# The edge stage's norm applied by ScalarE with scale and shift, and the stage's work spread over more slots

**Trace summary.** One profiled execution on the slowest core, in us unless ns is written; L12 is line 12 of the kernel. 1 busy time (PEld: TensorE's weight loads), 2 busy tenths in 40 slices (PEclk: granted clock), 3 DMA queues, 4 the chain that ended last, 5 costly groups with the idle time before them and its releaser, 6 DMA issues. The chain is left out here.

```text
span 1484.9 us, 25133 instructions
## 1 busy us (share of the span) xinstructions
PE 1324.0 (89%) x7857; PEld 1179.5 (79%) x7857; DVE 889.7 (60%) x2585; ACT 720.9 (49%) x1335; POOL 268.8 (18%) x318
## 2 busy tenths in 40 slices
PE   5799999999599999989998828777899999999997
PEld 3688888888487987877976827666699999999997
DVE  5813434343447758848747776488466676666664
ACT  2211111111146546446536513421488888888885
POOL 0044242411321000300000042144100101111011
PEclk9999999999779999999999958978999999999999
DMA  6000000000200000000000030000423233233310
GB/s 182 0 29 29 1 28 7 21 0 0 91 1 0 1 0 1 1 0 0 0 0 0 1 108 1 0 1 0 96 65 74 66 78 71 68 70 77 72 47 15
DMA packets 39361, 48.55 MB, mean 33 GB/s; under 512 B 5494, under 2 KB 23420, under 8 KB 39036
## 3 DMA queue, kind: packets, MB, share of 16 engines
q1 hardware_dynamic: 39292, 47.69, 12.7%
HBM read 18.31 MB, written 4.19 MB: 15 GB/s over the span
## 5 line engine op out<-in xcount | busy, mean ns | idle before, releaser
L1861 PEld LDWEIGHTS t_banks<-t_v,t_prob 128*128 128x128 f32 x2048 | 268.2, 192 | 21.4
L1861 PE MATMUL t_banks<-t_v,t_prob 128*128 128x66 f32 x2048 | 256.3, 268 | 0.0
L1747 DVE CUSTOM_DVE_ANT_0 t_masked<-t_banks,t_mask 128x512 f32<-128x512 f32 x256 | 176.3, 690 | 90.2 <-PE t_banks L1831 89.2
L891 ACT ACTIVATE d_gates<-d_banks,d_gate_bias 128x256 f32<-128x256 f32 (+2 forms) x312 | 157.9, 565 | 23.0 <-PE d_banks L98 20.7
L1676 ACT ACTIVATE t_prob<-t_banks 128x512 f32<-128x512 f32 x256 | 152.7, 596 | 18.0 <-PE t_banks L1848 14.3
L1681 ACT COPY t_banks<-t_mask_t 128x512 f32<-128x512 f32 x256 | 151.1, 590 | 9.2 <-PE t_banks L1904 1.1
L96 PE MATMUL d_banks<-d_h_split,d_wih_split 128*128 128x256 f32 (+2 forms) x312 | 107.3, 344 | 33.4 <-DVE d_h_split L946 27.0
L1848 PE MATMUL t_banks<-t_stack 98*128 98x512 f32 x256 | 117.2, 458 | 0.0
L98 PE MATMUL d_banks<-d_h_split,d_wih_split 128*128 128x256 f32 (+2 forms) x312 | 104.9, 336 | 0.0
L97 PE MATMUL d_banks<-d_h_split,d_wih_split 128*128 128x256 f32 (+2 forms) x312 | 104.8, 336 | 0.0
L1831 PE MATMUL t_banks<-t_stack 96*128 96x512 f32 x256 | 101.6, 399 | 0.0
(11 more groups left out here) (353 smaller groups left out, 3324.0 us busy)
## 6 DMA issues: line engine op xcount, KB each, us to landing
t_stack<-t_qk SPq DMA_DIRECT2D x192, 128.0 KB, 2.4
x_all<-in_x SPq DMA_DIRECT2D x16, 256.0 KB, 5.5
xt<-in_xT SPq DMA_DIRECT2D x16, 256.0 KB, 2.6
out<-x_all SPq DMA_DIRECT2D x16, 256.0 KB, 2.3
s_adjt<-in_adjT SPq DMA_DIRECT2D x1, 1024.0 KB, 5.2
s_adj<-in_adj SPq DMA_DIRECT2D x1, 1024.0 KB, 7.9
d_at<-in_adjT SPq DMA_DIRECT2D x1, 1024.0 KB, 5.4
d_wih<-in_WihT SPq DMA_DIRECT2D x1, 1024.0 KB, 4.9
```

The source lines that it names most:

```text
L891: act.activation(gates[:, k % 2, GATE[gate], 0:columns(k)], ps[:, n % RING, 0:columns(k)], ACT.Tanh, bias=gate_b[:, p - 1, GATE[gate]:GATE ...
L1747: dve.tensor_tensor_reduce(masked[:, t % 2], ps[:, S + t % 2], mask[:, c], 1.0, -BIG, ALU.add, ALU.min, low[:, m % 4, c:c + 1]).then_inc(m ...
L1861: last = pe.matmul(ps[:, O + m % 2, 2 * q * (DH + 1):2 * (q + 1) * (DH + 1)], prob[:, m % 4, c, q * P:(q + 1) * P], v_w[:, j, c, two:two + ...
```

**Timings so far.**

| | before |
|---|---|
| time, median of 3 runs | 1491.53 us (1486.86 to 1492.6) |
| the profiled execution's own time | 1486.77 us |
| its span in the profile | 1484.9 us |
| mean granted TensorE clock | 0.948 |
| TensorE matmul busy | 1324.0 us, 89% |
| VectorE busy | 889.7 us, 60% |
| ScalarE busy | 720.9 us, 49% |
| GpSimd busy | 268.8 us, 18% |

**Computes.**

```python
def _layernorm(x, axis=-1, eps=1e-05):
    m = jnp.mean(x, axis=axis, keepdims=True)
    v = jnp.var(x, axis=axis, keepdims=True)
    return (x - m) / jnp.sqrt(v + eps)

# third layer: x is (16, 512, 128), 256 edges, 4 heads
    ...
    attn = ex / denom[src]
    Vt = Xv[:, dst].transpose(1, 0, 2, 3)
    Y = jax.ops.segment_sum(attn[..., None] * Vt, src, num_segments=n)
    Y = Y.transpose(1, 0, 2, 3).reshape(bt, n, d)
    return Y @ W_out.T
...
x = _layernorm(x + _L0_gnn_ref(...))
x = _layernorm(x + _L1_gnn_ref(...))
x = _layernorm(x + _L2_gnn_ref(...))   # the edge stage
x = _layernorm(x + _L3_gnn_ref(...))
```

**Modification.** The norm of the edge stage is applied by ScalarE. VectorE computes shift = -mean * rstd for each of the four row blocks, and ScalarE writes rstd * sum + shift. The steps of a batch are moved apart: the lags now go up to six, so that seven slots are open at once. The product buffer y_av and the norm's buffers are four deep instead of two, and the order of VectorE's steps within a slot is changed to statistics, shift, first residual, second residual. The helper that lays out the slots is changed so that lags above four are possible; it then unrolls two groups of four batches ahead of the loop instead of one.

```diff
--- before.py
+++ after.py
@@ -72,18 +72,21 @@
 
 def staggered(eng, stages):
 
-
-
-    def slots(g, ts, first, final):
+    longest = max(lag for lag, _ in stages)
+    peel = 1 if longest <= GB else 2
+
+    def slots(g, ts):
         for t in ts:
             for lag, do in stages:
-                if not (first and t < lag) and not (final and t - lag >= GB):
-                    do(g, t - lag)
-
-    slots(0, range(GB), True, False)
-    with eng.Fori(1, NG) as g:
-        slots(g, range(GB), False, False)
-    slots(NG - 1, range(GB, GB + max(lag for lag, _ in stages)), False, True)
+                n = t - lag
+                if not (isinstance(g, int) and not 0 <= g * GB + n < BATCH):
+                    do(g, n)
+
+    for g in range(peel):
+        slots(g, range(GB))
+    with eng.Fori(peel, NG) as g:
+        slots(g, range(GB))
+    slots(NG - 1, range(GB, GB + longest))
 
 
 def f(ap):
@@ -110,10 +113,12 @@
         self.mean_var = sb("mean_var", [P, slots, C, 2])
         self.var_eps = sb("var_eps", [P, slots, C])
         self.rstd = sb("rstd", [P, slots, C])
+        self.shift = sb("shift", [P, slots, C])
         self.power = sb("power", [P, C])
         c = lambda n: Count(ctx.enter_context(nc.semaphore(f"{name}_{n}")), per, aside)
         self.summed, self.counted, self.averaged = c("summed"), c("counted"), c("averaged")
         self.eps_added, self.rooted, self.normed = c("eps_added"), c("rooted"), c("normed")
+        self.shifted = c("shifted")
 
     def dve_stats(self, dve, g, n, rows=None):
 
@@ -151,8 +156,27 @@
                                      self.rstd[:, k, c:c + 1], ALU.subtract, ALU.mult)
         last.then_inc(self.normed.sem, 1)
 
-    def start_dve(self, dve):
-        credit(dve, self.summed, self.counted, self.averaged, self.normed)
+    def dve_shift(self, dve, g, n):
+
+        k = n % self.slots
+        wait(dve, self.rooted, g, n)
+        dve.scalar_tensor_tensor(self.shift[:, k, :], self.mean_var[:, k, :, 0], -1.0, self.rstd[:, k, :],
+                                 ALU.mult, ALU.mult).then_inc(self.shifted.sem, 1)
+
+    def act_apply(self, act, g, n, out):
+
+        k = n % self.slots
+        wait(act, self.shifted, g, n)
+        for c in range(C):
+            last = act.activation(out(c), self.sum[:, k, c, :], ACT.Identity, bias=self.shift[:, k, c:c + 1],
+                                  scale=self.rstd[:, k, c:c + 1])
+        last.then_inc(self.normed.sem, 1)
+
+    def start_dve(self, dve, apply=True):
+        credit(dve, self.summed, self.counted, self.averaged, self.normed if apply else self.shifted)
+
+    def start_act(self, act):
+        credit(act, self.normed)
 
     def start_pool(self, pool):
         credit(pool, self.eps_added, self.rooted)
@@ -1410,10 +1434,10 @@
             tb = lambda n, s, t=F32: tmp.enter_context(nc.sbuf_tensor(n, s, t))
             aside = tmp.enter_context(nc.semaphore("y_aside"))
             count = lambda n: Count(tmp.enter_context(nc.semaphore(n)), GB, aside)
-            av = tb("y_av", [P, 2, EC, D])
+            av = tb("y_av", [P, 4, EC, D])
             av_s = tb("y_av_split", [P, 2, 2, EC, D], F32R)
             y_s = tb("y_y_split", [P, 2, 2, N], F32R)
-            norm = Norm(nc, tmp, "ln2", GB, aside)
+            norm = Norm(nc, tmp, "ln2", GB, aside, slots=4)
             ps = tmp.enter_context(nc.psum_tensor("y_banks", [P, 4, N], F32))
             av_done, av_hi, av_lo, y_ready, y_hi, y_lo, o_ready = (
                 count("y_" + n) for n in ("av_done", "av_hi", "av_lo", "y_ready", "y_hi", "y_lo", "o_ready"))
@@ -1427,38 +1451,42 @@
                 norm.start_pool(pool)
 
                 def weighted(g, n):
-                    wait_apart(pool, av_lo, g, n - 2)
+                    wait_apart(pool, av_lo, g, n - 4)
                     pool.tensor_tensor(
-                        av[:, n % 2].rearrange("p c (h d) -> p c h d", h=HEADS),
+                        av[:, n % 4].rearrange("p c (h d) -> p c h d", h=HEADS),
                         v_all[:, bass.ds(g * GB + n, 1)].rearrange("p a c (h d) -> p (a c) h d", h=HEADS),
                         e_all[:, :, bass.ds((g * GB + n) * HEADS, HEADS)].unsqueeze(3)
                         .to_broadcast([P, EC, HEADS, DH]), ALU.mult).then_inc(av_done.sem, 1)
 
-                staggered(pool, ((0, weighted), (3, lambda g, n: norm.pool_root(pool, g, n))))
+                staggered(pool, ((0, weighted), (4, lambda g, n: norm.pool_root(pool, g, n))))
 
             @block.scalar
             def _(act):
                 credit(act, av_hi, y_hi)
+                norm.start_act(act)
 
                 def av_high(g, n):
                     wait(act, av_done, g, n)
                     wait(act, y_ready, g, n - 2)
-                    act.copy(av_s[:, n % 2, 0], av[:, n % 2]).then_inc(av_hi.sem, 1)
+                    act.copy(av_s[:, n % 2, 0], av[:, n % 4]).then_inc(av_hi.sem, 1)
 
                 def y_high(g, n):
                     wait(act, y_ready, g, n)
                     wait(act, o_ready, g, n - 2)
                     act.copy(y_s[:, n % 2, 0], ps[:, n % 2]).then_inc(y_hi.sem, 1)
-                staggered(act, ((1, av_high), (2, y_high)))
+
+                def apply(g, n):
+                    norm.act_apply(act, g, n, lambda c: rows(g, n)[:, :, c].rearrange("p a d -> p (a d)"))
+                staggered(act, ((1, av_high), (3, y_high), (6, apply)))
 
             @block.vector
             def _(dve):
                 credit(dve, av_lo, y_lo)
-                norm.start_dve(dve)
+                norm.start_dve(dve, apply=False)
 
                 def av_low(g, n):
                     wait(dve, av_hi, g, n)
-                    dve.tensor_tensor(av_s[:, n % 2, 1], av[:, n % 2], f(av_s[:, n % 2, 0]),
+                    dve.tensor_tensor(av_s[:, n % 2, 1], av[:, n % 4], f(av_s[:, n % 2, 0]),
                                       ALU.subtract).then_inc(av_lo.sem, 1)
 
                 def y_low(g, n):
@@ -1468,14 +1496,12 @@
 
                 def statistics(g, n):
                     wait(dve, o_ready, g, n)
-                    wait(dve, norm.normed, g, n - 2)
-                    dve.tensor_tensor(norm.sum[:, n % 2].rearrange("p c d -> p (c d)"), ps[:, 2 + n % 2],
+                    wait(dve, norm.normed, g, n - 4)
+                    dve.tensor_tensor(norm.sum[:, n % 4].rearrange("p c d -> p (c d)"), ps[:, 2 + n % 2],
                                       rows(g, n).rearrange("p a c d -> p (a c d)"), ALU.add).then_inc(norm.summed.sem, 1)
                     norm.dve_stats(dve, g, n)
 
-                def apply(g, n):
-                    norm.dve_apply(dve, g, n, lambda c: rows(g, n)[:, :, c].rearrange("p a d -> p (a d)"))
-                staggered(dve, ((1, av_low), (2, y_low), (3, statistics), (4, apply)))
+                staggered(dve, ((4, statistics), (5, lambda g, n: norm.dve_shift(dve, g, n)), (2, av_low), (3, y_low)))
 
             @block.tensor
             def _(pe):
@@ -1498,7 +1524,7 @@
                         last = products(pe, ps[:, 2 + n % 2, cols], [y_s[:, n % 2, h, cols] for h in range(2)],
                                         [w_s[:, h, 2] for h in range(2)])
                     last.then_inc(o_ready.sem, 1)
-                staggered(pe, ((1, to_sources), (2, output)))
+                staggered(pe, ((2, to_sources), (3, output)))
                 for _ in range(16):
                     pe.matmul(ps[:, 0], w_s[:, 0, 2], scatter[:, 0], start=True, stop=True)
```

**Predicted.** The prediction took VectorE to set the pace before, and VectorE and TensorE waiting in turn after: 1491.5 us plus 17 for longer slots and 13 for the lowered clock, about 1521; forecast 1520, 8 in 10 between 1504 and 1542.

**Effect.** Run time went up by 3.1%.

| | before | after |
|---|---|---|
| time, median | 1491.66 us (1486.86 to 1492.6, 4 runs) | 1535.14 us (1534.24 to 1539.03, 4 runs) |
| the profiled execution's own time | 1486.77 us | 1534.24 us |
| its span in the profile | 1484.9 us | 1532.5 us |
| mean granted TensorE clock | 0.948 | 0.923 |

The ratio is 1.031, with a 95% interval of 1.0288 to 1.0332: the change makes the kernel slower by 3.1%.

The account below looks back on a forecast made before the run.

Parts of the forecast that it names:

- That VectorE sits out the products: Edge stage, VectorE's slot seam: residual then statistics of the same batch, so VectorE waits for TensorE and nothing overlaps.
- The circle at full clock: Edge stage loop: about 5.2 us a batch instead of 4.05; fifteen such slots add 17 us.
- The lowered clock: TensorE in the edge stage: at mean clock 0.7, 2.5 us of products become 3.6; 16 us, 13 after deductions.
- 2 us for the lowered clock of before: Subtracted from the 16 us of clock loss, for what the stage before already pays at a lowered clock.
- 1 us for the tail: Subtracted from the 16 us of clock loss in the edge stage, for the tail.
- The sum: Whole kernel: 1491.5 + 17 + 13 = about 1521 us, with 1520 us predicted.
- What VectorE was to be relieved of: VectorE's slot: apply (1.08 us) removed, shift added, leaving some 3.1 us of work.
- if VectorE did not have to sit the products out: Strongest contrary case: slot shrinks by 0.9 us, kernel near 1478 us; chance of faster by over 0.5% 0.06.
- The shift: VectorE's added step of four columns, estimated at 0.15 us, below one apply instruction (0.27 us).
- ScalarE's room: ScalarE in a slot: has room for the apply's four instructions of about 0.3 us.

**Why the prediction was right, and which of its terms were off.**

**The main cause.** In the changed kernel VectorE does the sum and statistics of a batch directly behind the second residual, which the output product of the same batch needs, and the sum needs that product. TensorE in turn cannot scatter the next batch before VectorE's first residual, which stands behind the sum. The two engines take turns in a circle, and TensorE's granted clock falls to 0.50 on top: VectorE's sums of two batches stand 7.16 us apart instead of 3.90, and the stage takes 121.4 us instead of 71.4. With this one line put back, and all the rest of the change kept, the kernel took 1475.65 us, against 1535.14 for the change and 1491.12 for before, measured beside it. With only this order put into the kernel before, it took 1548.05 us (one run). So the order is sufficient by itself, and the change without it is a gain of 1.0% (ratio 0.9901, interval 0.9873 to 0.993).

**That VectorE sits out the products.** The prediction read this from the lags and the list of steps. It held: VectorE is idle 4.22 us before a sum while TensorE works, and TensorE is idle 2.80 us before a scatter while VectorE works, in slots of 7.3 us. Queues that run strictly in order are why nothing steps around the wait; the Trainium skill says of ScalarE, VectorE and GpSimd that their queues are strict FIFO (PSUM — Partial Sum Buffer, Engine vs sequencer instructions), and this trace agrees: behind the waiting sum VectorE had a first residual whose input ScalarE had finished at 1006.68 and a shift whose input GpSimd had finished at 1012.75, and it started neither between 1012.05 and 1016.27.

**The circle at full clock: 17 us forecast, 19 measured.** The prediction put the slot (the time for one batch) at 5.2 us where it had been 4.05. With eight filler products of 512 columns, whose result nobody reads, put into TensorE's wait of each slot, the granted clock was 1.00 and the sums stood 5.17 us apart. The sums of before stood 3.90 us apart in the mean (973.9 to 1032.4), not 4.05, as the first and the last two slots are shorter. Fifteen times 1.27 us makes 19 us, and that kernel was 19.3 us slower than before (1510.45 against 1491.12). So here the mechanism and the size both held.

**The lowered clock: 13 us forecast, about 25 to 30 measured.** This is the term that was mis-sized. The prediction took a mean granted clock of 0.7 for the changed kernel, close to the 0.68 of the one stretch of before that it had read, where TensorE waited only 1.5 us in a slot of 4.05; with waits of 2.80 us it went lower. The clock stayed at 0.50, the lower level of 1.2 GHz, in the whole steady part, 984 to 1080 us. From the start of the first residual to the end of the output product pass 5.01 us (1011.02 to 1016.03), where before it was 2.95. The sums stand 7.16 us apart, against 5.17 at a clock of 1.00; fifteen times 1.99 makes 30 us. By the medians of the two kernels the clock is worth 24.7 us (1535.14 less 1510.45), and by the two profiled executions 28.4 (1534.24 less 1505.80), as the kernel with filler was profiled in its quickest run. Of the forecast's two deductions from this term, 2 us for the lowered clock of before and 1 us for the tail, no run shows the first by itself; the second went the other way, as the stage outside the sixteen sums grew by 1.1 us (from 12.9 to 14.0). The order of one engine's steps alone took the clock from 0.99 to 0.50, with all else in the changed kernel the same. The Trainium skill says: "Whether your matmuls stay warm is determined by your loop nest" (TensorE: Matmul & The Clock Gate, Loop structure matters more than you think). The traces agree in so far as that order is a part of the loop.

**The sum.** About 1521 us was added up from 17 and 13, and 1520 was forecast. The median is 1535.14, inside the range of 1504 to 1542 and 15 us above the forecast, mostly by the clock.

**What VectorE was to be relieved of.** The prediction had some 3.1 us of VectorE work left in a slot and named about 1478 us as the time if VectorE did not have to sit the products out. With the order put back a steady slot was 3.01 us, the sums stood 2.93 apart in the mean, and the time was 1475.65. The shift was put at 0.15 us and took 0.13.

**ScalarE's room.** The prediction gave ScalarE four instructions of about 0.3 us. Each took 0.48 us, and the four, which overlap a little, took 1.65 instead of 1.2; the price was too low, without effect on the time. The 0.3 us came from a cast, without operands for scale and shift. The Trainium skill gives 186 ns plus 0.833 ns a column, and 93 ns for each such operand (ScalarE: Activation LUTs, What ACT_TABLE_LOAD costs); for 128 columns and two operands that is an estimate of 479 ns, and the trace has 482 as the median. In the changed kernel ScalarE was off the path at either price: with its apply done twice the sums stood 7.16 us apart, as with the apply done once, and the kernel took 1540.09 us. With the order put back there is less room: ScalarE was busy 31.68 of 40 us, and no run doubled its work there.

**What stays open.** The kernel before with only the order changed, and the changed kernel with the apply doubled, were timed once each. The first lies 57 us above before, far outside the spread of the runs of before (1482.57 to 1493.19). The second lies 4.95 us above the median of the changed kernel: 2.7 us of it are seen in the tail of the stage, and the rest, about 2 us, is within the spread of the changed kernel's runs (1534.24 to 1539.03). Why the clock differs between the kernel before and the one with the order put back is not shown: from 984 to 1024 us it averaged 0.74 in the one and 0.99 in the other, with TensorE busy 33.01 and 32.67 of 40 us. No run varied TensorE's share by itself between these two.

**What to carry to other kernels.**

In a list of steps with lags, look at what stands on either side of the seam between two slots: a step that makes something for batch n at the end of a slot, and a step that needs the answer for the same n at the start of the next, have no time between them, however deep the buffers and however large the lags on the other engines. Count a step's distance from its answer in instructions of its own engine, not in slots. And where TensorE takes turns with another engine, work out the time at the lower clock too: here gaps of 2.80 us in slots of 7.3 went with a clock of 0.50 throughout, gaps of 1.5 us in slots of 4.05 with a mean of 0.74, and gaps of 0.83 us in slots of 5.2, with the filler products, with 1.00.

**What the runs showed of the hardware.**

- TensorE at half its clock can be the steady state of a loop. With TensorE busy 60.01 of 96 us in gaps of 2.80 us, the clock was 0.50 for the whole 96 us; with eight more products in each gap, whose result nobody reads, it was 1.00 for 64 us, and the kernel was 24.7 us faster for doing more.
- The busy share does not tell the clock. With the order put back TensorE had the same products in a slot of 3.01 us instead of 4.05, and was busy 32.67 of 40 us where it had been 33.01; the clock was 0.99 instead of 0.74.
- A wait that the trace puts down to one engine can be another's. Of the sum's 63.1 us of waits in the changed kernel, 25.5 stood against ScalarE; with ScalarE's apply done twice all 62.8 us stood against TensorE, and the mean slot stayed at 7.16 us.
